# Fused adaLN attention and mixture of experts: a new instruction order up to the second expert, inverse roots on GpSimd, a shorter routing

**Profile.** How to read it: one execution, slowest core, us unless ns; L and a number is a source line. 1 busy time by engine, 2 the same in 40 slices (tenths; PEclk the granted TensorE clock), 3 DMA queues, 4 the chain that set the end, 5 groups by cost and what they waited for, 6 DMA issues and landing times.

```text
span 114.5 us, 2334 instructions; the slowest of 8 cores (111.7 to 114.5 us)
## 1 busy us (share of the span) xinstructions
PE 100.7 (88%) x513; PEld 76.3 (67%) x513; DVE 82.9 (72%) x219; ACT 67.7 (59%) x138; POOL 64.0 (56%) x102
## 2 busy tenths in 40 slices
PE   3978599999999999997599967999999999999680
PEld 2436466585786999576566635878886888888470
DVE  1276856343934857863699999988929999979992
ACT  0425667356398594325996830574889898989000
POOL 5300478788887878787888887400005445295600
PEclk9999557999999999999999997699999999999999
DMA  1999930050504141414100000001997000000002
GB/s 38 293 243 305 318 123 6 0 189 0 183 0 130 53 133 59 125 59 123 66 0 0 3 0 6 0 6 29 186 272 247 4 0 0 0 0 6 0 6 92
DMA packets 4078, 9.45 MB, mean 83 GB/s; under 512 B 600, under 2 KB 1112, under 8 KB 4064
## 3 DMA queue, kind: packets, MB, share of 16 engines
q1 hardware_dynamic: 3472, 8.41, 24.6%
q0 software_dynamic: 160, 0.52, 1.6%
q10 hardware_dynamic: 432, 0.36, 1.5%
HBM read 9.01 MB, written 0.28 MB: 81 GB/s over the span
## 4 chain that ended last, share of the span: by engine, by line
PE 67%; DVE 11%; issue 10%; DMA 7%; ACT 1%; SPq 1%; DVEq 0%; ACTq 0%
PE bank L394 12%; PE bank L396 11%; PE bank L395 11%; PE bank L503 8%; PE bank L487 8%; DMA xn<-keys 7%; PE bank L389 7%; PE bank L418 4%; DVE a_lo L955 3%; PE bank L465 2%; SPq L285 1%; PE bank L478 1%; DVE tie L913 1%; PE bank L519 1%; PE bank L513 1%
## 5 line engine op out<-in xcount | busy, mean ns | idle before, releaser
L355 POOL TENSOR_TENSOR w_lo<-raw,w_hi 128x256 fp32r<-128x256 f32 x36 | 28.4, 790 | 5.5 <-POOL w_hi L353 0.6
L702 ACT ACTIVATE probs<-bank,cols_sb 128x512 f32<-128x512 f32 x36 | 24.3, 690 | 10.9 <-PE bank L396 8.3
L955 DVE TENSOR_TENSOR a_lo<-probs,a_hi 128x512 fp32r<-128x512 f32 x36 | 26.8, 773 | 0.3
L373 POOL TENSOR_TENSOR xn<-xn 128x512 f32<-128x512 f32 x6 | 10.9, 1823 | 21.9 <-DVE xn L970 21.6
L353 POOL CAST w_hi<-raw 128x256 fp32r<-128x256 f32 x36 | 16.2, 451 | 5.1 <-POOL w_lo L355 1.4
L394 PE MATMUL bank<-a_hi,w_hi 128*128 128x512 f32 (+1 forms) x40 | 15.5, 388 | 3.5 <-DVE a_lo L955 3.3
L947 DVE CAST a_hi<-probs 128x512 fp32r<-128x512 f32 x18 | 12.9, 714 | 6.0 <-ACT probs L702 6.0
L394 PE MATMUL bank<-h_hi,w_hi 128*128 128x512 f32 (+1 forms) x40 | 15.8, 396 | 1.5 <-ACT probs L702 1.1
L395 PE MATMUL bank<-h_lo,w_hi 128*128 128x512 f32 (+1 forms) x40 | 15.3, 383 | 0.0
L396 PE MATMUL bank<-h_hi,w_lo 128*128 128x512 f32 (+1 forms) x40 | 15.3, 383 | 0.0
L396 PE MATMUL bank<-a_hi,w_lo 128*128 128x512 f32 (+1 forms) x40 | 15.0, 375 | 0.0
(11 more groups left out here) (125 smaller groups left out, 160.4 us busy)
## 6 DMA issues: line engine op xcount, KB each, us to landing
raw<-experts SPq DMA_DIRECT2D x9, 512.0 KB, 4.1
probsT<-route_scratch SPq DMA_DIRECT2D x8, 256.0 KB, 6.9
xn<-keys SPq DMA_DIRECT2D x4, 256.0 KB, 4.5
wmod_sb<-wmod POOLq DMA_DIRECT2D x1, 256.0 KB, 7.2
x_own<-own SPq DMA_DIRECT2D x1, 256.0 KB, 9.4
mask_sb<-mask POOLq DMA_DIRECT2D x1, 256.0 KB, 8.9
out<-xT SPq DMA_DIRECT2D x2, 128.0 KB, 1.7
wqkv_sb<-wqkv ACTq DMA_DIRECT2D x1, 192.0 KB, 5.8
```

The lines of the kernel that those rows point to most:

```text
L355: nc.gpsimd.tensor_tensor(w_lo[:, s % SPLIT, at], raw[:, s % RAW, at], w_hi[:, s % SPLIT, at].bitcast(F32), ALU.subtract).then_inc(w_ready, 1)
L702: nc.scalar.activation(a_sb[:, u % 2, at], bank[UP_BANK[f]][:, :], ACT.Gelu, bias=cols_sb[:, COL_BU + u * FC + f:COL_BU + u * FC + f + 1]) ...
L955: nc.vector.tensor_tensor(a_lo[:, u % 2, at], a_sb[:, u % 2, at], a_hi[:, u % 2, at].bitcast(F32), ALU.subtract).then_inc(a_lo_done, 1)
```

**Starting point.**

| what | value |
|---|---|
| time, median of 3 runs (lowest to highest) | 116.43 us (115.33 to 117.66) |
| the profiled execution, its time | 116.03 us |
| its span, slowest core (all cores) | 114.5 us (111.7 to 114.5) |
| TensorE matmul busy | 100.7 us, 88% |
| VectorE / ScalarE / GpSimd busy | 82.9 / 67.7 / 64.0 us |
| chain that ended last: PE / DVE / issue / DMA | 67% / 11% / 10% / 7% |
| HBM read | 9.01 MB |

**Task.**

```python
# x (2, 2048, 128); D = 128; 8 experts + 1 shared, F = 512, top 2 of 8
mod = (silu(c) @ wmod).reshape(2, 6, 1, -1)        # sa, ca, ga, sb, cb, gb
ga = (2 * (ga >= 0) - 1) * maximum(abs(ga), 0.25)  # gb likewise
h = layernorm(x) * (1 + ca) + sa
x = x + ga * softmax(causal(h @ Wq @ (h @ Wk).T / sqrt(128))) @ (h @ Wv)
h = layernorm(x) * (1 + cb) + sb
scores = sigmoid(h @ gate_w.T + gate_bias)
top, idx = top_k(scores, 2); w = scatter(idx, top / (top.sum(-1) + 1e-6))
y[e] = gelu(h @ Wu[e].T + bu[e]) @ Wd[e].T + bd[e]
shared = (gelu(h @ sWu.T + sbu) @ sWd.T + sbd) * 0.1
x = x + gb * (sum_e(w[e] * y[e]) + shared)
```

**Patch.** The keys are loaded once into a tile of their own (`x_in`); the query rows (`x_own`) are taken from it and the mask is built on the chip, so two loads of 256 KB fall away. The order of loads is new: first the keys of group 0, then one load with the first modulation weights and the three attention weights, then the other groups. The inverse root is a power of -0.5 on GpSimd, the sigmoid's exponential a power of 1/e there. GpSimd has a step table of its own, ScalarE takes some of the weight roundings (`whi`). The step tables are new: tiles go in order of number, zero matmuls fall from 54 to 21, the second layer norm of the first tiles stands amid the attention. The up products of slots 0 and 1 are made in two halves of 256 columns each (`up0`, `up1`), both slots before the first `down`, each with its own banks; their Gelus and roundings are 128x256. The down product of slot u-2 now stands ahead of the up product of slot u. The routing has 10 steps, by pairwise comparison on 128x256 elements. The factor `gb` is applied once to the sum, on VectorE, and to the weights of the last two experts only. A lone "..." marks what is left out.

```diff
-ORDER = (0, 1, 3, 2)
+ORDER = (0, 1, 2, 3)
...
-ON_ACT = 3
-PIECES = (slice(0, 2 * P), slice(2 * P, OWN))
+
+ON_ACT = (3, 4, 4, 4)
+
+HALVES = 2
+HALF = OWN // HALVES
...
 TENSOR_STEPS = """
-    idle_mm:26 mods_mm:0 mods_mm:1 score_w_mm:0 idle_mm:3 xT_mm:0 mask_mm:0 shift_mm:0 idle_mm:2 xT_mm:1 ga_mm:0
-    q_mm:0 q_mm:1 idle_mm:9 row_mm:0
-    mask_mm:2 s_mm:0 idle_mm:4 xT_mm:2 s_mm:1 xT_mm:3 pT_mm:0 s_mm:2 q_mm:2 q_mm:3 pv_mm:0 s_mm:3 s_mm:4 pT_mm:1 s_mm:5
-    mask_mm:6 s_mm:6 pT_mm:2 attended_mm:0 pv_mm:1 pv_mm:2 pT_mm:3 s_mm:7 pT_mm:4 pT_mm:5 mask_mm:9 pT_mm:6
-    s_mm:8 s_mm:9 attended_mm:1 pv_mm:3 pv_mm:4 pv_mm:5 pT_mm:7 pv_mm:6 pT_mm:8 pT_mm:9 attended_mm:2 pv_mm:7
-    h2T_dve_mm:0 h2T_act_mm:0 pv_mm:8 pv_mm:9 h2T_dve_mm:1 h2T_act_mm:1 gap_mm:4 attended_mm:3 gap_mm:6 h2T_act_mm:2 gate_mm:0
-    gate_mm:1 gate_mm:2 up_mm:0 h2T_dve_mm:2 h2T_act_mm:3 h2T_dve_mm:3 gate_mm:3 up_mm:1
+    idle_mm:9 score_w_mm:0 idle_mm:6 mask_mm:0 mods_mm:0 idle_mm:3 shift_mm:0 idle_mm:1 xT_mm:0 mods_mm:1
+    xT_mm:1 q_mm:0 idle_mm:2 q_mm:1 s_mm:0 s_mm:1 mask_mm:2 ga_mm:0 xT_mm:2 s_mm:2 q_mm:2 row_mm:0 pT_mm:0
+    s_mm:3 s_mm:4 pT_mm:2 pv_mm:0 mask_mm:5 pT_mm:1 attended_mm:0 xT_mm:3 s_mm:5 pv_mm:1 q_mm:3 pv_mm:2 s_mm:6
+    h2T_act_mm:0 attended_mm:1 pT_mm:4 s_mm:7 s_mm:8 pT_mm:5 pT_mm:3 gate_mm:0 mask_mm:9 s_mm:9 pv_mm:3
+    h2T_dve_mm:0 pv_mm:4 pT_mm:6 h2T_act_mm:1 pv_mm:5 pT_mm:8 pT_mm:7 pv_mm:6 pT_mm:9 attended_mm:2 pv_mm:7
+    pv_mm:8 h2T_dve_mm:1 gate_mm:1 pv_mm:9 h2T_dve_mm:2 h2T_act_mm:2 attended_mm:3 up0:0 gate_mm:2 up1:0
+    h2T_act_mm:3 h2T_dve_mm:3 gate_mm:3 up0:1 up1:1
 """
 SCALAR_STEPS = """
...
+    table:0 diag:0 diag:1 diag:3 silu_exp:0 diag:2 norm_act:0 norm_act:1 xT_out:0 mods_out:0 xT_out:1 whi:0
+    norm_act:2 exp:0 xT_out:2 whi:1 q_out:2 row:0 exp:2 exp:1 norm_act:3 oT:0 pT_out:1 whi:3 exp:4 whi:4 oT:1
+    exp:3 exp:5 h2:0 pT_out:5 whi:6 exp:6 exp:7 exp:8 h2:1 oT:2 exp:9 pT_out:7 table:1 pT_out:9 whi:8 oT:3 h2:2
+    gelu0:0 whi:10 gelu0:1 gelu0:2 h2:3 hi0:1 hi0:2 gelu0:3 gelu1:0 hi0:3 gelu1:1 hi1:0 gelu0:4 gelu1:2 gelu0:5
+    gelu1:3 gelu0:6 hi0:5 gelu0:7 hi0:6 hi0:7 gelu1:4 hi1:3 gelu1:5 hi1:4 hi1:5 gelu1:6 hi1:1 gelu1:7 hi1:6
+    hi1:2 hi1:7
 """
 VECTOR_STEPS = """
...
+    stats:1 stats:3 stats:2 stats:0 silu:0 moments:0 silu:1 score_w:0 stats:5 stats:4 stats:7 stats:6 silu:2
+    moments:1 shift:0 norm_dve:0 mods:0 stats:14 shift:1 score_ca:0 q_scale:0 stats:11 q_bias:0 stats:8 stats:9
+    stats:13 stats:10 stats:12 moments:2 stats:15 moments:3 q_out:0 shift:2 q_out:1 max:0 max:1 value_g:0
+    row_sum:0 value_w:0 max:2 row_inv:0 neg_max:1 shift:3 pT_out:0 max:3 row_sum:1 max:4 row_inv:1 pT_out:2 x1:0
+    stats2:0 xT_out:3 max:5 moments2:0 neg_max:2 var_eps:0 q_out:3 xn2:0 max:6 x1:1 pT_out:4 row_sum:2 max:7
+    max:8 stats2:1 pT_out:3 logits:0 moments2:1 row_inv:2 var_eps:1 max:9 neg_max:3 h2_hi:0 xn2:1 h2_lo:0
+    pT_out:6 pT_out:8 row_sum:3 row_inv:3 x1:2 stats2:2 moments2:2 var_eps:2 xn2:2 h2_hi:1 logits:1 h2_lo:1
+    h2_hi:2 x1:3 h2_lo:2 stats2:3 moments2:3 var_eps:3 logits:2 hi0:0 xn2:3 lo0:0 h2_hi:3 h2_lo:3 logits:3 lo0:2
+    lo0:1 route:0 lo0:3 route:1 route:2 hi0:4 route:3 lo0:4 route:4 lo0:5 route:5 lo0:6 lo0:7 route:6 lo1:0
+    route:7 lo1:4 route:8 lo1:5 lo1:1 route:9 lo1:6 lo1:3 lo1:2 lo1:7
 """
-ROUTE_STEPS = (1, 2, 1, 0, 0, 0, 0, 0, 0)
-GATED = ((), (), (), (), (0, 1), (2, 3), (4, 5), (6, 7), ())
-WEIGHED = ((), (), (0,), (), (), (1, 2), (3, 4), (5,), (6,))
+POOL_STEPS = """
+    mask:0 rstd:0 rstd:1 wide:0 rstd:2 gates:0 wlo:0 mods2:0 rstd:3 wlo:1 resid:0 whi:2 wlo:2 wlo:3 rstd:4 wlo:4
+    whi:5 wlo:5 wlo:6 rstd:5 whi:7 wlo:7 rstd:6 wlo:8 whi:9 wlo:9 rstd:7 wlo:10 whi:11 sig:0 wlo:11 whi:12
+    wlo:12 whi:13 wlo:13 whi:14 wlo:14 whi:15 wlo:15 whi:16 wlo:16 whi:17 wlo:17
+"""
...
+WEIGHED = ((), (), (0,), (), (1,), (2, 3), (4,), (5,), (6,))
...
-            for g in range(GROUPS):
-                sync.dma_start(xn[:, group_cols(g)], keys[g]).then_inc(keys_in[g], 16)
-            sync.dma_start(x_own[:, :], own).then_inc(own_in, 16)
+            sync.dma_start(x_in[:, group_cols(0)], keys[0]).then_inc(keys_in[0], 16)
+            sync.dma_start(first_sb[:, :], first).then_inc(first_in, 16)
+            for g in range(1, GROUPS):
+                sync.dma_start(x_in[:, group_cols(g)], keys[g]).then_inc(keys_in[g], 16)
+            sync.dma_start(wmod_sb[:, :], wmod).then_inc(wmod_in, 16)
...
+            def inverse_root(norm):
+                tiles = norm_tiles(norm)
+                if norm < GROUPS:
+                    pool.wait_ge(*done("moments", norm))
+                    chained(nc.gpsimd.tensor_scalar(var_eps[:, norm, 0:tiles], moments[:, norm, 0:tiles, 1], LN_EPS, None,
+                                                    ALU.add))
+                else:
+                    pool.wait_ge(*done("var_eps", norm - GROUPS))
+                nc.gpsimd.tensor_tensor(rstd[:, norm, 0:tiles], var_eps[:, norm, 0:tiles], minus_half[:, 0:tiles],
+                                        ALU.pow).then_inc(MADE["rstd", "pool"], 1)
...
+
+            def split(i):
+
+                s, at = i // 2, slice(i % 2 * F, (i % 2 + 1) * F)
+                return (s, w_hi[:, s % SPLIT, at], w_lo[:, s % SPLIT, at], raw[:, s % RAW, at])
+
+            def weights_high(i):
+                s, hi, lo, given = split(i)
+                if i:
+                    pool.wait_ge(*done("wlo", i - 1))
+                nc.gpsimd.tensor_copy(hi, given).then_inc(MADE["whi", "pool"], 1)
+
+            def weights_low(i):
+                s, hi, lo, given = split(i)
+                if i:
+                    pool.wait_ge(*done("wlo", i - 1))
+                pool.wait_ge(*done("whi", i))
+                nc.gpsimd.tensor_tensor(lo, given, hi.bitcast(F32), ALU.subtract).then_inc(MADE["wlo", "pool"], 1)
+
...
+                elif step == "sig":
+                    pool.wait_ge(base_ready, 1)
+                    for p in range(TILES):
+                        pool.wait_ge(*done("logits", p))
+                    nc.gpsimd.tensor_tensor(score[:, :, :], base_e[:, :].unsqueeze(1).broadcast_to([P, TILES, E]),
+                                            logits[:, :, :], ALU.pow).then_inc(MADE["sig", "pool"], 1)
...
+            def up_half(u, h):
+
+                at = slice(h * HALF, (h + 1) * HALF)
+                pe.wait_ge(*done("wlo", 2 * u))
+                for p in range(2 * h, 2 * h + 2):
+                    pe.wait_ge(*done("h2_lo", p))
+                if h == 0:
+                    for n in range(CHUNK[TILES] - RING, CHUNK[TILES]):
+                        pe.wait_ge(*done("exp", n))
+                for f in range(FC):
+                    if h and f % 2 == 0:
+                        for i in (f, f + 1):
+                            pe.wait_ge(*done(f"gelu{u}", i))
+                    fs = tile_cols(f)
+                    three(half_bank(u, FC * h + f), w_hi[:, u, fs], w_lo[:, u, fs], h2_hi[:, at],
+                          h2_lo[:, at]).then_inc(half_done[u], 1)
...
-            for u in range(1, SLOTS):
+                elif step in ("up0", "up1"):
+                    up_half(int(step[-1]), n)
+
+            for u in range(2, SLOTS):
+                down(u - 2)
                 up(u)
-                if u == 3:
-
-                    pe.wait_ge(weight_ready, 1)
+                if u == 2:
+                    pe.wait_ge(*done("route", 9))
                     for t in range(TILES):
                         last = nc.tensor.transpose(weightT_ps[0:E, tile_cols(t)], weight[:, t, :], ident[:, :])
                     last.then_inc(weightT_mm, 1)
-                down(u - 1)
                 if u == 4:
                     pe.wait_ge(weightT_ready, 1)
                     transposes(x1T_ps, x1[:, :], TILES).then_inc(x1T_mm, 1)
-            down(SLOTS - 1, HALVES)
+            down(LAST - 1)
+            down(LAST, HALVES)
...
+            def first_gelu(u, i):
+
+                act.wait_ge(half_done[u], i // 2 * 2 + 2)
+                if i == 0:
+                    for p in range(u, TILES, 2):
+                        for m in chunks(p):
+                            act.wait_ge(*done("pT_mm", m))
+                col = COL_BU + u * FC + i % FC
+                nc.scalar.activation(a_sb[:, u, unit_cols(i)], half_bank(u, i), ACT.Gelu,
+                                     bias=cols_sb[:, col:col + 1]).then_inc(MADE[f"gelu{u}", "act"], 1)
...
+            def route(step):
+
+                v, scores = nc.vector, score[:, :, :]
+                if step == 0:
+                    dve.wait_ge(*done("sig"))
+                    made = v.tensor_scalar(scores, scores, 1.0, None, ALU.add)
                 else:
+                    dve.wait_ge(*done("route", step - 1))
+                    if step == 1:
+                        made = v.reciprocal(scores, scores)
+                    elif step == 2:
```

(127 more changed lines are left out.)

800 lines of the change are left out of this document (352 added, 448 removed).

**Estimate beforehand.** The prediction took TensorE to bound the kernel, busy for all 26.00 us between 21 and 47 us at full clock. Its terms: 116.4 - 3.5 - 2.5 - 3.5 + 1.5 = 108.4 us, range 103.5 to 113.5 us.

**Effect.** Run time went up by 2.4%.

The kernel after the change takes 118.66 us (median of 4 runs, 117.93 to 122.92), the kernel before 115.88 us (median of 4). The ratio is 1.024, with a 95% interval of 1.013 to 1.035: it is slower, where 108.4 us was forecast; whether by more than 2% the interval leaves open. (The ratio leaves the run of 122.92 us out, in which one die ran at a lower clock.) The profiled execution took 117.93 us; its spans are 115.5 to 116.4 us.

A forecast was written before the change was run, and what follows sets the result against it.

The forecast's parts named there:

- against it: Counter-term: sixteen half-size Gelus and their roundings, and roots queuing behind GpSimd's weight splits, counted at +1.5 us.
- case for a slower kernel: Slow GpSimd powers behind splits delay norms of tiles 2 and 3; TensorE idles, clock falls: 119 us; chance 0.05.
- The start: 13 to 21 us, clock 0.64: 21 zero matmuls for 54, lighter beginning, scores at once; -3.5 us.
- The transition: From 45.54 us: ten zero matmuls (1.8 us) and slot 1's 1.15 us Gelu wait go; earlier norms; -2.5 us.
- Slots 0 and 1: First slots: shorter routing and later down products remove -3.5 us of 5.0 us from low-part waits and low clock.
- The half clock: 68 to 75 us: TensorE at 0.76 clock after low-part waits, costing 1.7 us, part of the first slots' 5.0 us.

**Why the prediction was wrong.**

The forecast was 108.4 us, 8 us below the kernel before; the measured time is 118.66 us against 115.88 us, a ratio of 1.024 (1.013 to 1.035).

The main cause is one instruction. The change makes the sigmoid's exponential as a power on GpSimd, 32 values per partition, and it takes 5.48 us on every core; ScalarE's exponential took 0.23 us. VectorE takes its work in order and stood 5.0 us in front of its first routing step; the low parts of slot 0 stood behind that step, and TensorE waited 6.5 us for them. With a multiplication in place of the power and nothing else changed (the exponential is then left out), that wait was 1.5 us and the kernel took 113.37 us, 5.3 us less. With the exponential back on ScalarE, for two table loads of 1.28 us, it took 113.54 us. And the power alone, put into the kernel before, made that one slower by 3% (120.22 us, ratio 1.030, 1.013 to 1.047).

The step of the prediction that failed is the term "against it", +1.5 us for half-size Gelus and roundings and for roots that queue behind GpSimd's weight splits. It had no price for the power of the 32 logits at all, and that power cost 5.3 us. The prediction's case for a slower kernel, at 119 us, did name a slow power on GpSimd, but looked for it in the roots of the layer norms, so that the measured 118.66 us lies near it by luck. The roots have 1 or 4 values per partition, took 0.55 and 1.04 us, and did no such harm: the last tile went from its moments to its normalised rows (start to start) in 1.45 us, against 1.93 us with the logarithm, exponential and Newton step of before. The diff holds two kinds of powers; neither has a row in the trace of before, and the one with eight times the values of the largest root was not priced. With a new operation of unknown speed on the way to the end, a chance of 0.05 for slower was too small.

The other steps, by the kernel with the multiplication, which holds all of the change but the power (start times are medians over the cores):

- The start, forecast at -3.5 us for fewer zero matmuls and a lighter beginning: it was right in kind and nearly in size. The first product of scores started at 17.1 us, not 20.0 us. The low clock did not go with the zero matmuls: from 13 to 21 us the granted clock on core 3 was 0.65 in the kernel after, 0.64 before, so that the first scores now run in it (0.50 from 17 to 18 us). TensorE's first transposes waited 1.1 us for the score weights, which stand on VectorE behind a wait for the second power. The prediction also counted 17 zero matmuls in that stretch and just ahead of it; from 10.7 to 20 us the trace of before has 14, and four more follow from 21 us.
- The transition, forecast at -2.5 us for ten zero matmuls and a wait for a Gelu: it failed. The zero matmuls are gone, but from the first scores to the first up product the kernel takes 30.4 us where it took 28.9 us. Part of that is the low clock under the first scores: on core 3 of the kernel after the first four products of scores took 2.0 us, where two took 0.9 us at full clock before. Another part is waits: on core 3 TensorE, busy for 26.00 of the 26 us from 21 to 47 us before, was busy for 24.93 in the kernel after, with one wait of 0.5 us for a normalised tile. From the first up to the first down product it takes 10.4 us, where 9.3 us were taken before: the wait of 1.15 us for a Gelu is gone, but ahead of half-size products stand waits of 0.6 and 0.5 us for Gelus, and ahead of the first down product one of 1.5 us for a low part. A zero matmul on the path is a gain only if what follows it is ready earlier.
- Slots 0 and 1, forecast at -3.5 us for a shorter routing and later down products: behind the first down product the kernel gained about 1 us (53.2 us against 54.3 us). VectorE's sixteen half-size low parts took 12.2 us in all, 0.79 us on average, where one took 0.41 us with GpSimd idle; before, the eight full-size ones of the same slots took 6.1 us on core 3. The weight splits are also wider than before (512 columns, 1.3 us, against 256 columns, 0.7 to 1.3 us); sixteen times 0.41 us would be 6.6 us, an estimate, so the rest is time lost beside the splits, and no run tells how much of it comes from the wider splits and how much from the doubled number of low parts. Leaving out eight of the ten routing steps brought no more than 0.4 us, and six low parts beside the weight splits then took 1.1 us each. The Trainium skill, "GPSIMD Engine Reference", section Key points, says that GpSimd shares its SBUF interfaces with VectorE, with contention for VectorE instructions that are in a 2-port perf mode or have two SBUF inputs. A low part has two inputs, and the trace agrees: 1.1 us beside the splits against 0.41 us.
- The half clock, forecast to go (1.7 us): it moved. It stands right behind the longest wait of TensorE in these slots, at 62.5 us after the change (a wait of 6.5 us), at 58.6 us with the multiplication (1.5 us) and, with the routing steps moved behind the low parts of slot 0, at 69.2 us (2.7 us).

The terms of the forecast sum to -8.0 us. The change without the power brought -2.7 us (116.04 to 113.37), and the power took +5.3 us. The four stretches above add up to -1.4 us only, as they are medians over the cores; the time goes by the slowest core, whose span fell from 114.5 to 111.8 us.

**What to carry to other kernels.**

Before an operation is moved to another engine, list every use of it in the diff with its elements per partition, and price the largest; if no row has it, the chances should say so. An in-order engine that waits for a slow result holds everything behind it. To put the waiting step behind the work that the critical engine needs next is a remedy only if the waiting engine has room for it later: here it brought the time only from 118.66 to 117.06 us. Two table loads on a busy engine can be cheaper than avoiding them: here 2.6 us of loads replaced a power of 5.48 us and the kernel gained 5.1 us.

**What the runs showed of the hardware.**

- A power on GpSimd (two fp32 inputs) took 0.55 us for 1 value per partition, 1.04 us for 4 and 5.48 us for 32, in all partitions at once. That is about 0.16 us for each further value ((1.04 - 0.55)/3 and (5.48 - 0.55)/31). A multiplication of the 32 values took 0.30 us. A subtraction (the low part of a weight split) took 0.72 us for 256 values in the kernel before and 1.27 us for 512 in the kernel after, about 0.002 us for each further value. The Trainium skill, "GPSIMD Engine Reference", section Elementwise — side-by-side cycle accounting, measures an addition of 2048 values at 4497 ns, which is 0.002 us a value; the subtractions here agree. By them the power's 0.16 us for a value is some 70 times as much, an estimate ((1.27 - 0.72)/256 is 0.0021).
- A 128x256 low part on VectorE took 0.41 us with GpSimd idle (at 64.03 us in the run with ScalarE's exponential, where GpSimd stood idle from 63.3 to 65.8 us), 1.1 us on average beside GpSimd's weight splits and up to 1.51 us (at 49.69 us in the kernel after, beside a split of 1.33 us). Small instructions with one input are held too: the routing's addition on 128x4 values took 1.26 us beside a split and ended with it, and 0.16 us with GpSimd idle. The rows are of VectorE and GpSimd in the kernel after, and of VectorE in the run with ScalarE's exponential:

```profile
66.72 1.26 DVE L897 TENSOR_SCALAR total<-total 128x4 f32<-128x4 f32 x1
66.67 1.30 POOL L381 TENSOR_TENSOR w_lo<-raw,w_hi 128x512 fp32r<-128x512 f32 x1
...
63.96 0.16 DVE L896 TENSOR_SCALAR total<-total 128x4 f32<-128x4 f32 x1
```

- The power does not slow VectorE: 0.42 us for a low part at 56.59 us, in the run with the routing moved back, where the power ran from 53.04 to 58.52 us.
